# Two-layer graph network on one core: first stage reordered around x, W0 and the adjacency

## The edit

x and the edge weights are issued on ScalarE's queue instead of SP's, W0 comes second on SP's queue and in two halves with a semaphore each. ScalarE's accumulator gives minus the mean of x directly, without a step of VectorE; the squares of x come after both halves of `w_hi`. On VectorE `adj` stands ahead of both halves of W0's low part, `sup_scale` is made there instead of on GpSimd, and x plus bias stands behind `sup_lo`. All low parts of `wdst_r` are VectorE's, in fours. TensorE counts two groups of edges ahead of the support product, takes W0's low part by halves, runs `weighted(0, 2)` ahead of the aggregate and `weighted(2, 8)` behind it, and the aggregate goes by source block, both row halves for each. ScalarE's helper for the high parts of `wdst_r` is now `wdst_high`, and its later calls are cut otherwise (not shown). Declarations are left out too.

```diff
@@ -191,16 +190,16 @@
...
             sp.dma_start(ed_i[:], edges).then_inc(in_edges, 16)
-            for h in range(NH):
-                sp.dma_start(x_sb[:, h], x[h * P:(h + 1) * P, :]).then_inc(in_x[h], 16)
-            sp.dma_start(ew[:], edge_w).then_inc(in_ew, 16)
-            for s in range(NW):
-                src = w0 if s == 0 else wt[s - 1]
+            w0_rows = w0.rearrange("(c p) f -> p c f", p=P)
+            sp.dma_start(raw[:, 0, 0:PC], w0_rows[:, 0:PC]).then_inc(in_w0_first, 16)
+            sp.dma_start(raw[:, 0, PC:DC], w0_rows[:, PC:DC]).then_inc(in_w[0], 16)
+            for s in range(1, NW):
+                src = wt[s - 1]
                 if s >= RAW:
...
                 sp.dma_start(raw[:, s % RAW], src.rearrange("(c p) f -> p c f", p=P)).then_inc(in_w[s % RAW], 16)
-                if s == 0:
+                if s == 1:
                     sp.dma_start(row_bias[:, 0:1], rows[:, 0:1]).then_inc(in_bias0, 16)
...
@@ -229,10 +228,6 @@
...
             nc.gpsimd.tensor_tensor(dn[:], deg0[:], half_neg[:], ALU.pow).then_inc(dn_made, 1)
-            pool.wait_ge(rs_made, 1)
-            pool.wait_ge(dn_made, 1)
-            nc.gpsimd.tensor_tensor(sup_scale[:], dn[:], rs[:, 0], ALU.mult).then_inc(sscale_made, 1)
...
@@ -241,6 +236,16 @@
...
         def _(act):
+            for h in range(NH):
+                act.dma_start(x_sb[:, h], x[h * P:(h + 1) * P, :]).then_inc(in_x[h], 16)
+            act.dma_start(ew[:], edge_w).then_inc(in_ew, 16)
+            def high_of_w0(p):
+                act.wait_ge(in_w0_first if p == 0 else in_w[0], 16)
+                part = slice(p * PC, (p + 1) * PC)
+                nc.scalar.activation(w_hi[0][:, part], raw[:, 0, part], ACT.Copy).then_inc(whi_made, 1)
...
@@ -279,34 +283,33 @@
...
                 act.wait_ge(in_x[h], 16)
-                nc.scalar.activation(scratch[:], x_sb[:, h], ACT.Copy, accum_out=x_sum[:, h:h + 1]).then_inc(sum_made, 1)
-                act.wait_ge(sum_made, h + 1)
-            for h in range(NH):
+                nc.scalar.activation(scratch[:], x_sb[:, h], ACT.Copy, scale=-1.0 / D,
+                                     accum_out=x_nmean[:, h:h + 1]).then_inc(mean_made, 1)
                 act.wait_ge(mean_made, h + 1)
+            for h in range(NH):
                 nc.scalar.activation(u[:, h], x_sb[:, h], ACT.Relu, bias=x_nmean[:, h:h + 1]).then_inc(u_made, 1)
-            for h in range(NH):
-                nc.scalar.activation(scratch[:], x_sb[:, h], ACT.Square, bias=x_nmean[:, h:h + 1],
-                                     accum_out=x_sq[:, h:h + 1]).then_inc(sq_made, 1)
-                act.wait_ge(sq_made, h + 1)
-            high(0)
+            high_of_w0(0)
             for i in range(2):
...
                                      ACT.Copy).then_inc(thi_made, 1)
-            wdst(0, range(13))
+            high_of_w0(1)
+            for h in range(NH):
+                nc.scalar.activation(scratch[:], x_sb[:, h], ACT.Square, bias=x_nmean[:, h:h + 1],
+                                     accum_out=x_sq[:, h:h + 1]).then_inc(sq_made, 1)
+                act.wait_ge(sq_made, h + 1)
+            src_chunks(0, 8)
+            wdst_high(range(4))
             act.wait_ge(deg_done, 1)
...
                                  ACT.Copy).then_inc(deg_copied, 1)
-            src_chunks(0, 4)
-            wdst(0, range(13, 14))
+            wdst_high(range(4, 10))
             for h in range(NH):
...
                                      scale=sup_scale[:, h:h + 1]).then_inc(suphi_made, 1)
-            src_chunks(4, 4)
-            wdst(1, LOW_BY_ACT)
-            wdst(0, range(14, 16))
+            src_chunks(8, 8)
...
@@ -400,46 +403,44 @@
...
-            for h in range(NH):
-                dve.wait_ge(sum_made, h + 1)
-                nc.vector.tensor_scalar(x_nmean[:, h:h + 1], x_sum[:, h:h + 1], -1.0 / D, None,
-                                        ALU.mult).then_inc(mean_made, 1)
...
             nc.vector.tensor_tensor(ew_lo[:], ew[:], ew_hi[:].bitcast(F32), ALU.subtract).then_inc(ew_ready, 1)
-            for c in range(GRP + 4, EC, 4):
-                onehot_chunks(c, 4)
-            dve.wait_ge(sq_made, NH)
-            nc.vector.tensor_scalar(ve[:, 0], x_sq[:], 1.0 / D, EPS, ALU.mult, ALU.add).then_inc(ve_made, 1)
-            low(0, 0)
-            for i in range(2):
+            def t_low(i):
                 dve.wait_ge(thi_made, i + 1)
...
+            for c in range(GRP + 4, EC - 4, 4):
+                onehot_chunks(c, 4)
+            t_low(0)
+            onehot_chunks(EC - 4, 4)
+            dve.wait_ge(sq_made, NH)
+            nc.vector.tensor_scalar(ve[:, 0], x_sq[:], 1.0 / D, EPS, ALU.mult, ALU.add).then_inc(ve_made, 1)
+            t_low(1)
             dve.wait_ge(eye_made, 1)
...
                                                op1=ALU.add).then_inc(adj_made, 1)
+            low(0, 0)
             low(0, 1)
-            dve.wait_ge(in_bias0, 16)
-            for h in range(NH):
-                nc.vector.tensor_tensor(x_sb[:, h], x_sb[:, h], row_bias[:, 0], ALU.add).then_inc(xb_made, 1)
+            dve.wait_ge(rs_made, 1)
+            dve.wait_ge(dn_made, 1)
+            nc.vector.tensor_tensor(sup_scale[:], dn[:], rs[:, 0], ALU.mult).then_inc(sscale_made, 1)
             wdst_low(0, 4)
...
                                                op1=ALU.subtract).then_inc(suplo_made, 1)
-            wdst_low(4, 2)
+            dve.wait_ge(in_bias0, 16)
+            for h in range(NH):
+                nc.vector.tensor_tensor(x_sb[:, h], x_sb[:, h], row_bias[:, 0], ALU.add).then_inc(xb_made, 1)
...
@@ -465,12 +466,12 @@
...
             nc.vector.tensor_tensor(ve[:, 1], mv[:, :, 1], eps1[:], ALU.add).then_inc(ve_made, 1)
-            wdst_low(8, 2)
+            wdst_low(4, 4)
             for h in range(NH):
...
                                         ALU.subtract, ALU.mult).then_inc(xn_made, 1)
-            wdst_low(10, 2)
+            wdst_low(8, 4)
...
@@ -641,9 +642,6 @@
...
                 mm.then_inc(turned, 1)
-            for g in range(1, NG - 1):
-                count_group(g)
...
@@ -664,6 +662,8 @@
...
+            count_group(1)
+            count_group(2)
             pe.wait_ge(thi_made, 2)
...
@@ -679,40 +679,42 @@
...
             times_weight(sup_ps, 0, 1, [(1, 0)], False, False)
-            low_wait(0)
-            for h in range(NH):
-                times_weight(sup_ps, 0, h, [(0, 1)], False, True).then_inc(sup_done, 1)
+            for p in range(PIECE):
+                pe.wait_ge(wlo_made, p + 1)
+                for h in range(NH):
+                    for c in range(p * PC, (p + 1) * PC):
+                        mm = nc.tensor.matmul(sup_ps[h][:], t_hi[:, c, h * P:(h + 1) * P], w_lo[0][:, c],
+                                              start=False, stop=c == DC - 1)
+                    if p == PIECE - 1:
+                        mm.then_inc(sup_done, 1)
...
                     pe.wait_ge(wdst_hi, c + 1)
-                    if c in LOW_BY_ACT:
-                        pe.wait_ge(wdst_lo_act, LOW_BY_ACT.index(c) + 1)
-                    else:
-                        pe.wait_ge(wdst_lo, c + 1 - sum(a < c for a in LOW_BY_ACT))
+                    pe.wait_ge(wdst_lo, c + 1)
                     for m in range(NH):
...
                             mm.then_inc(aw_done, 1)
-                if c % GRP == GRP - 1 and c < EC - 1:
-                    mm.then_inc(srcs_used, 1)
+                    if c % GRP == GRP - 1 and c < EC - 1:
+                        mm.then_inc(srcs_used, 1)
+            weighted(0, 2)
             pe.wait_ge(deg_copied, 1)
-            for h in range(NH):
-                for part, made, tile in ((0, suphi_made, sup_hi), (1, suplo_made, sup_lo)):
-                    for q in range(NH):
-                        pe.wait_ge(made, q + 1)
+            for part, made, tile in ((0, suphi_made, sup_hi), (1, suplo_made, sup_lo)):
+                for q in range(NH):
+                    pe.wait_ge(made, q + 1)
+                    for h in range(NH):
                         mm = nc.tensor.matmul(agg_ps[h][:], adj[:, q, h * P:(h + 1) * P], tile[:, q],
                                               start=part == 0 and q == 0, stop=part == 1 and q == NH - 1)
-                mm.then_inc(agg_done, 1)
-            weighted(0, 8)
+                        if part == 1 and q == NH - 1:
+                            mm.then_inc(agg_done, 1)
+            weighted(2, 8)
...
@@ -723,7 +725,7 @@
...
-            weighted(8, 4)
+            weighted(10, 2)
...
```

More of the change, by code:

```diff
@@ L40 @@
 NG = EC // GRP
-LOW_BY_ACT = range(6, 8)
 NW = 1 + K + 1
@@ L91, in build @@
         ew_lo = sb("ew_lo", [P, EC], F32)
-        x_sum = sb("x_sum", [P, NH], F32)
         x_nmean = sb("x_nmean", [P, NH], F32)
@@ L153, in build @@
         in_w = [sem(f"in_w{i}") for i in range(RAW)]
+        in_w0_first = sem("in_w0_first")
         out_done = sem("out_done")
@@ L159, in build @@
```

(41 more changed lines are left out.)

## What the kernel has to compute

```python
# L0: graph convolution on the normalized rows, added to x
h = maximum(layernorm(x), 0)                      # x: 256 x 512
support = h @ W0                                  # 512 x 512
adj = zeros(256, 256).at[src, dst].set(1) + eye   # 4096 edges, duplicates count once
d = rsqrt(adj.sum(axis=1, keepdims=True))
x = x + (d * adj * d.T) @ support + bias0
# L1: Chebyshev graph convolution, K = 5, on the normalized rows
h = maximum(layernorm(x), 0)
xn = layernorm(h) * gamma + beta
prop(t) = segment_sum(norm_w[:, None] * t[src], dst)   # norm_w from edge_weight
out = sum over k of T_k @ cheb_W[k].T + cheb_b         # T_0 = xn, T_1 = prop(T_0), ...
x = x + xn @ lin_W.T + lin_b + leaky_relu(out, 0.01)
```

## Baseline

| | |
|---|---|
| time, median of 3 | 90.91 us (90.83 to 92.72) |
| span of the profiled execution | 88.8 us |
| TensorE matmul busy | 81.5 us, 92% |
| VectorE busy | 68.4 us, 77% |
| ScalarE busy | 52.6 us, 59% |
| GpSimd busy | 6.8 us, 8% |
| DMA, mean | 105 GB/s, 9.29 MB |
| chain that ended last | PE 71%, DMA 8%, DVE 6%, ACT 3%, POOL 3% |

### One profiled run, no edit

One profiled execution on the slowest core, in us unless ns is written; L12 is line 12 of the kernel. 1 busy time (PEld: TensorE's weight loads), 2 busy tenths in 40 slices (PEclk: granted clock), 3 DMA queues, 4 the chain that ended last, 5 costly groups with the idle time before them and its releaser, 6 DMA issues.

```text
span 88.8 us, 1146 instructions
## 1 busy us (share of the span) xinstructions
PE 81.5 (92%) x386; PEld 64.4 (72%) x386; DVE 68.4 (77%) x114; ACT 52.6 (59%) x90; POOL 6.8 (8%) x14
## 2 busy tenths in 40 slices
PE   5999939998994999999999999999999999999960
PEld 3678627883781888888888888888878887888830
DVE  2899997896997899999949443393288399696990
ACT  5297599978999899999992064380246220220000
POOL 7000015070004000000000003000000000000000
DMA  0769930039600000278900390001830000000023
GB/s 15 258 239 328 363 121 7 0 52 392 265 0 4 0 4 0 28 289 262 367 6 0 103 364 5 0 0 11 325 137 7 0 0 0 0 0 0 0 116 120
DMA packets 5141, 9.29 MB, mean 105 GB/s; under 512 B 656, under 2 KB 912, under 8 KB 5136
## 3 DMA queue, kind: packets, MB, share of 16 engines
q1 hardware_dynamic: 5136, 9.23, 30.0%
HBM read 8.70 MB, written 0.52 MB: 104 GB/s over the span
## 4 chain that ended last, share of the span: by engine, by line
PE 71%; DMA 8%; DVE 6%; ACT 3%; POOL 3%; issue 2%; SPq 2%; DVEq 0%; POOLq 0%; ACTq 0%
PE bank L660 41%; PE bank L769 13%; PE bank L697 12%; DMA raw<-w 8%; PE bank L619 2%; DVE sup_lo L437 2%; PE bank L711 2%; DVE stats L459 1%; ACT w_hi L258 1%; POOL rs L237 1%; PE bank L722 1%; POOL sup_scale L234 1%; ACT t_hi L294 1%; SPq L195 1%; DVE x L448 1%
## 5 line engine op out<-in xcount | busy, mean ns | idle before, releaser
L397 DVE TENSOR_TENSOR w_lo<-raw,w_hi 128x1024 fp32r<-128x1024 f32 x14 | 16.6, 1218 | 1.0 <-ACT w_hi L258 1.0
L660 PE MATMUL bank<-w_hi,t_hi 128*128 128x512 f32 x56 | 14.6, 396 | 1.3 <-ACT t_hi L294 1.3
L258 ACT ACTIVATE w_hi<-raw 128x1024 fp32r<-128x1024 f32 x14 | 14.0, 1053 | 2.4 <-DMA raw<-w 1.4
L697 PE MATMUL bank<-wdst_r,src_r 128*128 128x512 f32 x64 | 15.4, 392 | 0.0
L660 PE MATMUL bank<-w_hi,t_lo 128*128 128x512 f32 x56 | 14.4, 393 | 0.0
L660 PE MATMUL bank<-w_lo,t_hi 128*128 128x512 f32 x56 | 14.4, 396 | 0.0
L697 PEld LDWEIGHTS bank<-wdst_r,src_r 128*128 128x128 f32 x64 | 11.9, 188 | 2.6
L266 ACT ACTIVATE wdst_r<-onehot,ew_hi 128x256 fp32r<-128x256 bf16 x32 | 13.4, 503 | 0.0
L660 PEld LDWEIGHTS bank<-w_hi,t_hi 128*128 128x128 f32 x56 | 10.4, 188 | 3.9 <-ACT t_hi L294 1.6
L660 PEld LDWEIGHTS bank<-w_lo,t_hi 128*128 128x128 f32 x56 | 10.5, 188 | 2.4
L660 PEld LDWEIGHTS bank<-w_hi,t_lo 128*128 128x128 f32 x56 | 10.4, 188 | 2.3
(11 more groups left out here) (103 smaller groups left out, 93.6 us busy)
## 6 DMA issues: line engine op xcount, KB each, us to landing
raw<-wt SPq DMA_DIRECT2D x6, 1024.0 KB, 5.3
raw<-w SPq DMA_DIRECT2D x1, 1024.0 KB, 7.2
x_sb<-x SPq DMA_DIRECT2D x2, 256.0 KB, 2.9
row_bias<-rows SPq DMA_DIRECT2D x1, 512.0 KB, 6.1
row_bias<-rows SPq DMA_DIRECT2D x1, 256.0 KB, 7.4
out<-res SPq DMA_DIRECT2D x1, 256.0 KB, 2.0
out<-res SPq DMA_DIRECT2D x2, 128.0 KB, 1.8
ed_i<-edges SPq DMA_DIRECT2D x1, 32.0 KB, 1.8
```

The source lines that it names most:

```text
L258: nc.scalar.activation(w_hi[slot][:, part], raw[:, s % RAW, part], ACT.Copy).then_inc(whi_made, 1)
L397: nc.vector.tensor_tensor(w_lo[slot][:, part], raw[:, s % RAW, part], w_hi[slot][:, part].bitcast(F32), ALU.subtract).then_inc(wlo_made, 1)
L660: mm = nc.tensor.matmul(ps[h][:], (t_hi, t_lo)[a][:, c, h * P:(h + 1) * P], (w_hi, w_lo)[w][slot][:, c], start=first and n == 0 and c == 0 ...
L697: mm = nc.tensor.matmul(aw_ps[m][:], src_r[:, (c // GRP) % 2, c % GRP, m * P:(m + 1) * P], wdst_r[:, c].rearrange("p t n -> p (t n)"), sta ...
```

## Timing with the edit

New time over old: 1.0472, so slower.

The changed kernel takes 95.28 us, median of 4 (94.54 to 96.87). The ratio to the kernel before is 1.0472, 95% interval 1.0418 to 1.0525: 4.3 us slower. Of its four executions, 94.54 and 94.73 us show a mean granted TensorE clock of 0.982, 95.83 shows 0.964, and 96.87, which the ratio leaves out as slow, 0.960. From these means the clock was low for some 3.3 us in the first two and for about 7 in the others (an estimate: what is missing to 1, times the span, over the 0.5 by which it falls). The trace is of the execution of 94.54 us; its span is 92.7 us, against 88.8 before.

A forecast was written before the change was run, and what follows sets the result against it. TensorE was taken as the bound from about 12.8 us. x1 0.6 us sooner, but transposes 2.0 later, with 0.95 given back and a little of that lost: net +1.2, 92.2; forecast 92.3, between 91.0 and 95.0.

The forecast's parts named there:

- Direction and place: TensorE ahead of the second layer's transposes: stands from about 23 to 27.7 for VectorE's low parts; kernel slower, net +1.2 us.
- Two chunks fewer behind the transposes: TensorE behind the transposes: only two chunks of the weighted adjacency follow instead of four, which gives 0.95 us back.
- the fall of the clock: TensorE's clock in the long wait: matmuls behind it take twice as long, 2 to 3 us more lost, four chances in ten.
- The first stage: Up to x1: one-hots end near 13, last count near 14.0, sup_hi 1.4 us sooner, x1 near 24.1, 0.6 us sooner.
- the 1.09 us of `sup_scale` on GpSimd: First stage: sup_scale no longer costs 1.09 us on GpSimd behind dn, so sup_hi starts near 18.8 instead of 20.24.
- The normalization: VectorE behind x1: variance done near 26.4, low parts of chunks 8 to 11 after the normalization, last ones near 29.8.
- The sum: Start of the second layer's transposes: near 30.8, 2.0 us later than before, after last low parts and four 0.24 us matmuls.
- x plus bias stands behind `sup_lo` on VectorE: VectorE ahead of x1: x plus bias, 1.28 us, takes back half of the 1.4 us won, leaving 0.6.

## Looking back

### Why the prediction was wrong in size

The kernel is 4.3 us slower because TensorE runs out of work between the aggregate and the normalized rows. The low parts of chunks 4 to 9 of the weighted adjacency are now made by VectorE behind the variance and behind the normalization of `x1`, and TensorE, which now runs all these chunks ahead of the transposes, stands 4.21 us for the first of them. In the kernel before, chunks 4 to 7 had their low parts ahead of `x1`, two of them by ScalarE, and 8 and 9 ran behind the transposes. With the low parts of 4 to 9 given to ScalarE and nothing else changed, 3.1 of the 4.3 us went; the same late low parts put alone into the kernel before made it 2.8 us slower. The second cause is one transfer of 16 KB: the edge weights, now third on ScalarE's queue, land 5.5 us after issue, VectorE's one-hots stand 1.39 us for them, and with only this transfer moved back to SP's queue 1.75 us went. With both undone the changed kernel took 90.38 us, no different from before.

Point by point:

- *Direction and place.* The prediction said that TensorE would stand from about 23 to 27.7 for the low parts, that the transposes would come later for it, and that the kernel would be slower. TensorE stood from 25.17 to 29.38: the place was right and the length within half a microsecond. Two chunks fewer behind the transposes gave back what was forecast, 0.95 us: the first weight product of layer 1 followed them by 1.83 us instead of 2.80. It forecast 92.3 us, at most 95.0, and put the largest chance, 0.51, on a time within 2%; the time was 95.28. Its sum is 0.1 off (90.91 and 1.2 make 92.1), and the fall of the clock stands in its range but hardly in 92.3: four chances in ten of 2 to 3 us would be 1.0 us on average.

- *The first stage, the step that failed.* The prediction took the end of the one-hots near 13 us from the profile before, put the last count near 14.0 and `x1` 0.6 us sooner than before. The one-hots ended at 14.86, the counts at 15.97, and the second half of `x1` started 1.04 us later than before. It looked at which queue brings x and W0 sooner, and not at the smallest transfer in the diff, although VectorE's in-order stream has the cast of the edge weights ahead of 24 of the 32 one-hot chunks. A gain of 0.6 was a loss of 1.0: 1.6 us of the miss. Most of it is VectorE's 1.39 us wait: with the edge weights alone moved back to SP's queue `x1` ended at 24.35 us, where the forecast had 24.1. Nor was the 1.09 us of `sup_scale` on GpSimd won: it was made at 19.92 instead of 20.20, because the power ahead of it on GpSimd took 1.22 us instead of 0.70, and ScalarE started `sup_hi` only at 20.67, without a gap behind six high parts.

  The Trainium skill (DMA: Bandwidth & Descriptors, section "Queues, rings and completion order") says that SP and ACT each own one row of rings on the same DMA engines, and that an engine goes round between the rows that have work, packet by packet. The landing times fit that without proving it: x took 2.9 us to land (median) when it stood ahead of W0 on one queue, 3.5 when W0 came on the other, and 3.1 there with the edge weights moved back. The edge weights stood behind both halves of x in the kernel before too, on SP's queue with W0 behind them, and landed after 3.1 us. So their place behind x does not by itself make 5.5; whether W0 under way on the other queue or ScalarE's queue itself does, no run tells.

  The loss also varies: in traces of three kernels with this queueing the edge weights landed after 5.5, 5.9 and 7.4 us. In the last, the kernel with the low parts of chunks 4 to 9 by ScalarE, TensorE stood 2.09 us for one-hots, its clock fell to 0.50 right behind that, and that execution took 94.24 us against 91.46 to 92.13 for the others. The changed kernel's two longest executions, 95.83 and 96.87 us, show the clock low for about twice as long as the traced one; that they had this second fall is likely and not shown.

- *The normalization, left out.* VectorE now makes four low parts just when GpSimd raises the variance to its power. That small operation takes 1.64 us there, 1.11 in the kernel before, where VectorE made two low parts in 0.69 us, and 0.69 with both causes undone, where VectorE made none. In the kernel before, and below it with both causes undone:

```profile
19.11 1.09 POOL L234 TENSOR_TENSOR sup_scale<-dn,rs 128x2 f32<-128x2 f32 x1
27.11 1.11 POOL L237 TENSOR_TENSOR rs<-ve,half_neg 128x2 f32<-128x2 f32 x1 [6.91 <-DVE ve L467]
```

```profile
27.23 0.69 POOL L233 TENSOR_TENSOR rs<-ve,half_neg 128x2 f32<-128x2 f32 x1 [8.78 <-DVE ve L476]
```

  The prediction took the 1.1 us of before, so 0.5 us of the miss. The Trainium skill (SBUF — State Buffer, section "Who interferes with whom") says that a VectorE instruction with two SBUF inputs contends with a GpSimd instruction that reads SBUF, and that the port pair the two share is an exclusive lock. VectorE's low parts here have two such inputs, `onehot` and `ew_lo`. The times agree: GpSimd ended 0.55 us behind VectorE's low parts in the changed kernel (29.78 against 29.23) and in the kernel before (28.22 against 27.67).

- *The clock.* The prediction gave the fall four chances in ten and 2 to 3 us. It fell, from 1.00 to 0.50, and came back about 3 us later. Keeping TensorE busy with useless matmuls in the wait held the clock at 1.00 and gave back 0.8 us, where the 95% intervals of the two ratios still overlap (0.4 us against the changed kernel's executions of 94.54 and 94.73 us alone); in the traces the transposes came 1.15 instead of 1.62 us behind the last low parts, 0.5 us sooner. Its price was over-sized, because the last low parts end at 31.95 in any case and hold the transposes nearly as long. Where less of it is hidden it costs more: in the kernel before with its low parts made late, the first weight product followed the transposes by 3.90 us instead of 2.80.

- *The sum.* Transposes were forecast at 30.8 and came at 33.57. 1.6 us of that is the later `x1`, 0.5 the slower power on GpSimd, and some 0.6 the clock: the last low parts were ready at 31.95, four matmuls of 0.24 us behind them would have let the transposes start near 33.0 (an estimate; the traces with and without the fall differ by 0.5).

- *What the rest of the change is worth.* Nothing that can be measured: with both causes undone the ratio is 0.9976 (0.9943 to 1.0010). There the first weight product starts at 11.51 us instead of 12.85, but `x1` starts at 23.21 against 23.08: `sup_hi` starts at 19.98 only, 0.26 us sooner than before, behind six high parts on ScalarE, and x plus bias stands behind `sup_lo` on VectorE, as the prediction said. With TensorE also kept busy ahead of the transposes they came 0.68 us sooner than before, but ScalarE made `t_hi` late, behind the high parts in front of it: the second product of layer 1 started at 33.51 as before, and the time was 90.57 us.

### What to carry to other kernels

When a change reorders an in-order engine, list for every matmul in the stretch which operand is made last and where that now stands in its engine's stream; a block that used to fill a dependency wait is worth its full length only while its operands are early. Give the smallest transfer in a diff the same look as the largest: what counts is how much of an engine's stream stands behind it. And where an engine stands for microseconds, ask whether a later operand hides the price of a slower clock before adding that price to the sum.

### What the runs showed of the hardware

- TensorE's clock fell behind waits of 4.2 us and of 2.6 us in every execution of the kernels that had them, and stayed at the lower level for about 3 us where a trace shows it. It also fell behind one of 2.1 us in the one execution traced with it. In a kernel whose trace shows a wait of 1.9 us it fell in 2 of 10 executions, and these took 0.5 to 0.8 us more (90.80 and 91.07 against a median of 90.32 of the other eight).
- A transfer of 16 KB took 2.7 to 2.9 us to land as second on SP's queue, 3.1 to 3.3 behind both halves of x on SP's queue with W0 behind it, and 5.5 to 7.4 behind x on ScalarE's queue, with W0 under way on SP's.
- The power of 256 numbers that GpSimd makes behind the variance of `x1` took 0.69, 1.11 or 1.64 us by what VectorE did beside it, and ended 0.55 us behind VectorE's operation in the two longer ones. A multiplication of that size took 1.09 us on GpSimd, from 19.11 to 20.20, beside low parts that VectorE ended at 20.15, and 0.16 on VectorE; what it takes on GpSimd alone no run shows.
